# Mamba prelude taken by batch: convolution from PSUM, one tap and the copies on ScalarE, squares in PSUM, inverse root at full width

### What does this kernel compute?

```python
# mod = (silu(c) @ wmod) in six parts; h = layernorm(x) * (1 + ca) + sa
x = x + ga * _L0_attn_ref(h, ...)        # two Mamba layers (the part the change touches)
...
def _mamba_block(x, norm_w, Win, conv_w, conv_b, Wx, Wdt, bdt, A_log, Dp, Wout):
    xn = x * jax.lax.rsqrt(jnp.mean(x * x, axis=-1, keepdims=True) + EPS) * norm_w
    xz = jnp.einsum('bld,ed->ble', xn, Win)
    xc, z = jnp.split(xz, 2, axis=-1)
    h = causal depthwise conv over l, D_CONV = 4 taps (conv_w)
    xc = jax.nn.silu(h + conv_b)
    dBC = jnp.einsum('ble,re->blr', xc, Wx)
    dt, Bm, Cm = jnp.split(dBC, [DT_RANK, DT_RANK + D_STATE], axis=-1)
    delta = jax.nn.softplus(jnp.einsum('blr,er->ble', dt, Wdt) + bdt)
    A = -jnp.exp(A_log)
    deltaA = jnp.exp(delta[..., None] * A)
    BX = (delta * xc)[..., None] * Bm[:, :, None, :]
    hs = jax.lax.associative_scan(_scan_op, (deltaA, BX), axis=1)[1]
    y = jnp.einsum('blen,bln->ble', hs, Cm) + Dp * xc
    return jnp.einsum('ble,de->bld', y * jax.nn.silu(z), Wout)
for i in range(2):
    x = x + _mamba_block(x, norm_w[i], ...)
```

### What was edited?

- The mean square is one 128x512 matmul per chunk with a 128x128 matrix of 1/128, so that it comes out on all partitions; the inverse root is exp(-0.5 ln(v + eps)) on ScalarE at full width. The narrow sums, the square root, the reciprocal and the spreading matmuls go.
- xc of each unit is projected into two neighbouring PSUM banks and stays there. ScalarE makes the last tap (`last_tap`) into `xs`, and VectorE adds the three others from PSUM. The padded tile and its copies go.
- Projections, convolutions and the dBC products are ordered by batch. The copies of dBC move from VectorE to ScalarE.
- The squares of the factors are written to PSUM, over the bank pair of the unit's dt product, and no longer to SBUF (`hs`). `positive(2)`, `positive(3)`, `exponential(2)` and `exponential(3)` stand later in the order.

```diff
--- before.py
+++ after.py
@@ -260,10 +260,8 @@
         flat = sb("flat", [P, NB * NH2 * SEQ])
         flat2 = sb("flat2", [P, NB * NH2 * SEQ])
         drive = flat2[:, :].rearrange("p (r t) -> p r t", r=RING)
-        PADW = NCONV - 1 + SEQ
-        work = sb("work", [P, NH2 * NB * PADW])
-        pad = work[:, :].rearrange("p (m b t) -> p m b t", m=NH2, b=NB)
-        prod = work[:, 0:RING * CH].rearrange("p (r t) -> p r t", r=RING)
+        work = sb("work", [P, RING * CH])
+        prod = work[:, :].rearrange("p (r t) -> p r t", r=RING)
         parts = work[:, 0:NPART * NB * CH // 2].bitcast(BF16).rearrange("p (k b t) -> p k b t", k=NPART, b=NB)
         hs = sb("hs", [P, 3, SEQ])
         xn = hs[:, 0:2, :].rearrange("p m t -> p (m t)")
...
-        MORE_AT = 2
+        DL = (4, 2, 0, 6)
...
@@ -338,7 +333,7 @@
                 if n == 0:
                     sp.wait_ge(b_stored[b], 16)
                 if g == 0:
-                    sp.wait_ge(ms_ready, 1)
+                    sp.wait_ge(normed, NCH)
                 if g == 2:
                     sp.wait_ge(b_stored[NB - 1], 16)
                     sp.wait_ge(dl_ready, NB * NH2)
...
@@ -359,7 +353,6 @@
...
-            pool.wait_ge(conv_done, 4)
...
@@ -400,47 +393,74 @@
         def _(pe):
             for c in range(NCH):
                 pe.wait_ge(squared, c + 1)
-                mm = column_means(pe, T, rs, c, 4)
-            mm.then_inc(ms_ready, 1)
-            pe.wait_ge(rstd_ready, 1)
-            for c in range(NCH):
-                spread_column(pe, T, rstd, c).then_inc(spread_ready, 1)
+                pe.matmul(ps[:, 4 + c, :], T["mean_w"][:, :], rs[:, chunk(c)], start=True, stop=True).then_inc(ms_ready, 1)
             pe.wait_ge(loaded, 112)
-            for c in range(NCH):
-                pe.wait_ge(normed, c + 1)
-                for m in range(4):
-                    if c == 0 and m == 0:
-                        pe.wait_ge(normed, NCH)
-                    if c >= 2:
-                        pe.wait_ge(z_ready, 2 * (c - 1))
-                        pe.wait_ge(xc_copied, 2 * (c - 1))
-                    pe.matmul(ps[:, (c % 2) * 4 + m, :], win[:, m * P:(m + 1) * P], xn[:, chunk(c)],
-                              start=True, stop=True).then_inc(proj_ready, 1)
+
+            def project(b, m, bank):
+
+                for c in range(2):
+                    pe.wait_ge(normed, 2 * b + c + 1)
+                    mm = pe.matmul(ps[:, bank + c, :], win[:, m * P:(m + 1) * P], xn[:, chunk(2 * b + c)],
+                                   start=True, stop=True)
+                mm.then_inc(xc_ready, 1)
+
+            def project_z(c, bank):
+
+                for m in range(NH2):
+                    pe.matmul(ps[:, bank + m, :], win[:, (NH2 + m) * P:(NH2 + m + 1) * P], xn[:, chunk(c)],
+                              start=True, stop=True).then_inc(zp_ready, 1)
+
+            def make_dbc(b, bank):
+
+                for m in range(NH2):
+                    pe.wait_ge(xs_ready, 2 * b + m + 1)
+                    for c in range(2):
+                        mm = pe.matmul(ps[0:ROWS, bank + c, :], wx[:, m, :], xs[:, m, chunk(2 * b + c)],
+                                       start=(m == 0), stop=(m == NH2 - 1))
+                        if m == NH2 - 1:
+                            mm.then_inc(dbc_ready, 1)
+
+            def make_delta(u):
+
+                b, m = divmod(u, NH2)
+                for c in range(2):
+                    mm = pe.matmul(ps[:, DL[u] + c, :], wdt[:, m * P:(m + 1) * P], dbc[0:RK, chunk(2 * b + c)],
+                                   start=True, stop=True)
+                mm.then_inc(dl_ready, 1)
+
+            project(0, 0, 0)
+            project(0, 1, 2)
+            pe.wait_ge(logged, NCH)
+            project_z(0, 4)
+            project_z(1, 6)
+            pe.wait_ge(z_ready, 2)
+            project(1, 0, 4)
+            pe.wait_ge(z_ready, 4)
+            project(1, 1, 6)
+            pe.wait_ge(conv_done, 1)
+            project_z(2, 0)
+            pe.wait_ge(wx_zero, NH2)
+            pe.wait_ge(conv_done, 2)
+            make_dbc(0, 2)
+            pe.wait_ge(z_ready, 6)
+            project_z(3, 0)
+            pe.wait_ge(dt_copied, 2)
+            pe.wait_ge(conv_done, 3)
+            make_delta(0)
+            make_delta(1)
+            pe.wait_ge(conv_done, 4)
+            make_dbc(1, 6)
+            pe.wait_ge(dt_copied, 4)
             pe.wait_ge(z_ready, 8)
-            pe.wait_ge(xc_late, 4)
-            pe.wait_ge(pad_zero, 2 * NH2)
-            for b in range(NB):
-                pe.wait_ge(xs_ready, 2 * b + 2)
-                for c in (2 * b, 2 * b + 1):
-                    for m in range(NH2):
-                        mm = pe.matmul(ps[0:ROWS, c, :], wx[:, m, :], xs[:, m, chunk(c)],
-                                       start=(m == 0), stop=(m == NH2 - 1))
-                    mm.then_inc(dbc_ready, 1)
-                pe.wait_ge(dt_copied, 2 * b + 2)
-                for m in range(NH2):
-                    u = b * NH2 + m
-                    for c in range(2):
-                        mm = pe.matmul(ps[:, (4 + 2 * u + c) % 8, :], wdt[:, m * P:(m + 1) * P],
-                                       dbc[0:RK, chunk(2 * b + c)], start=True, stop=True)
-                    mm.then_inc(dl_ready, 1)
+            make_delta(2)
+            make_delta(3)
             pe.wait_ge(small, 2)
 
-            pe.wait_ge(ab_ready, 2)
...
-                    mm = pe.matmul(ps[:, HT, (b * NTB + k) * NS:(b * NTB + k + 1) * NS], dbc[:, at:at + P], T["ident"][0:ROWS, CROW],
+                    mm = pe.matmul(ps[:, DL[0], (b * NTB + k) * NS:(b * NTB + k + 1) * NS], dbc[:, at:at + P], T["ident"][0:ROWS, CROW],
                                    start=True, stop=True)
             mm.then_inc(ct_ready, 1)
 
...
                     pe.matmul(ps[:, c, :], diag_d[:, m, :], xs[:, m, chunk(2 * b + c)],
                               start=True, stop=False, skip_group_check=True)
 
-            pe.wait_ge(ab_ready, NB * NH2)
-            pe.wait_ge(vmax, NB * NH2)
+            pe.wait_ge(log_step, 4 * len(factors) - 1)
+            start_sum(0, 0)
+            pe.wait_ge(log_step, 4 * len(factors))
             spread_c(0)
-            start_sum(0, 0)
             pe.wait_ge(ct_copied, 1)
...
@@ -506,32 +526,57 @@
         def _(act):
             for c in range(NCH):
                 act.activation(rs[:, chunk(c)], h[:, chunk(c)], ACT.Square).then_inc(squared, 1)
-            act.wait_ge(ms_ready, 1)
-            act.activation(rstd[:, :], ps[:, 4, 0:TOK // P], ACT.Sqrt, bias=T["eps"][:, 0:1]).then_inc(std_ready, 1)
             for c in range(NCH):
-                if c >= 2:
-                    for m in range(NH2):
-                        act.wait_ge(pad_zero, 2 * NH2)
-                        act.wait_ge(proj_ready, 4 * c + 1 + m)
-                        act.activation(pad[:, m, 1, NCONV - 1 + (c - 2) * CH:NCONV - 1 + (c - 1) * CH],
-                                       ps[:, (c % 2) * 4 + m, :], ACT.Copy).then_inc(xc_late, 1)
+                act.wait_ge(ms_ready, c + 1)
+                act.activation(rs[:, chunk(c)], ps[:, 4 + c, :], ACT.Ln, bias=T["eps"][:, 0:1]).then_inc(logged, 1)
+            for c in range(NCH):
+                act.wait_ge(logged, c + 1)
+                act.activation(rs[:, chunk(c)], rs[:, chunk(c)], ACT.Exp, scale=-0.5).then_inc(rstd_ready, 1)
+            act.wait_ge(loaded, 112)
+
+            def last_tap(b, m, bank):
+
+                act.wait_ge(xc_ready, NH2 * b + m + 1)
+                act.activation(xs[:, m, b * SEQ:(b + 1) * SEQ].rearrange("p (a t) -> p a t", a=2), ps[:, bank:bank + 2, :],
+                               ACT.Copy, scale=chan[:, m, TAP + NCONV - 1:TAP + NCONV]).then_inc(tapped, 1)
+
+            def silu_of_z(c, bank):
+
                 for m in range(NH2):
-                    act.wait_ge(proj_ready, 4 * c + 3 + m)
-                    act.activation(silu_z[:, m, chunk(c)], ps[:, (c % 2) * 4 + NH2 + m, :], ACT.Silu)\
-                       .then_inc(z_ready, 1)
-            act.wait_ge(loaded, 112)
-            for b in range(NB):
-                for m in range(NH2):
-                    t = slice(b * SEQ, (b + 1) * SEQ)
-                    act.wait_ge(conv_done, 2 * b + m + 1)
-                    act.activation(xs[:, m, t], xs[:, m, t], ACT.Silu, bias=chan[:, m, CB:CB + 1]).then_inc(xs_ready, 1)
-            act.activation(rate[:, :, :], chan[:, :, AL:AL + NS], ACT.Exp).then_inc(neg, 1)
+                    act.wait_ge(zp_ready, NH2 * c + m + 1)
+                    act.activation(silu_z[:, m, chunk(c)], ps[:, bank + m, :], ACT.Silu).then_inc(z_ready, 1)
+
+            def silu_of_x(b, m):
+
+                t = slice(b * SEQ, (b + 1) * SEQ)
+                act.wait_ge(conv_done, NH2 * b + m + 1)
+                act.activation(xs[:, m, t], xs[:, m, t], ACT.Silu, bias=chan[:, m, CB:CB + 1]).then_inc(xs_ready, 1)
+
```

(138 more changed lines are left out.)

### Where does the old version spend its time?

How to read it: one execution, slowest core, us unless ns; L and a number is a source line. 1 busy time by engine, 2 the same in 40 slices (tenths; PEclk the granted TensorE clock), 3 DMA queues, 4 the chain that set the end, 5 groups by cost and what they waited for, 6 DMA issues and landing times. The chain is left out here.

```text
span 1704.6 us, 23986 instructions
## 1 busy us (share of the span) xinstructions
PE 1393.7 (82%) x8053; PEld 798.1 (47%) x8053; DVE 1128.1 (66%) x1963; ACT 947.5 (56%) x1756; POOL 608.9 (36%) x518
## 2 busy tenths in 40 slices
PE   7819888954888858999988389999999999986593
PEld 6304444522444434555545135554455454445483
DVE  1789999579999845555546377777677677722131
ACT  2467777366777525445535246666666566652351
POOL 1259887038888301000003243333333333301203
PEclk8959999886999979999997579999999899996796
DMA  1025553013555100000002565656565556504462
GB/s 57 5 98 199 185 185 125 14 55 123 187 195 184 53 20 10 1 1 1 1 1 81 188 196 184 193 172 195 170 209 175 174 166 191 151 1 108 140 194 75
DMA packets 123894, 198.70 MB, mean 117 GB/s; under 512 B 16276, under 2 KB 93058, under 8 KB 123645
## 3 DMA queue, kind: packets, MB, share of 16 engines
q1 hardware_dynamic: 122125, 193.49, 35.7%
q0 software_dynamic: 1648, 3.68, 0.7%
HBM read 152.93 MB, written 43.81 MB: 115 GB/s over the span
## 5 line engine op out<-in xcount | busy, mean ns | idle before, releaser
L396 POOL TENSOR_TENSOR m_flat<-m_du,m_brow 128x1024 f32<-128x1024 f32 x128 | 306.6, 2406 | 58.4 <-DVE m_hs L673 43.7
L1632 ACT ACTIVATE l_probT<-ps 128x1024 f32<-128x1024 f32 x256 | 260.8, 1021 | 111.9 <-PE ps L1533 110.7
L673 DVE TENSOR_TENSOR_SCAN m_hs<-ps,m_flat 128x1024 f32<-128x1024 f32 x128 | 291.5, 2278 | 0.0
L1443 POOL TENSOR_TENSOR l_band<-l_band,l_rel 128x512 f32<-128x512 f32 x64 | 67.1, 1049 | 349.9 <-DMA l_band<-rel_rows 349.9
L1669 DVE TENSOR_REDUCE l_seen<-ps 128x1 f32<-128x128 f32 (+2 forms) x192 | 119.5, 622 | 105.8 <-PE ps L1504 105.8
L568 ACT ACTIVATE ps<-m_delta,m_rate 128x1024 f32<-128x1024 f32 x128 | 143.2, 1120 | 78.9 <-DVE m_hs L673 78.6
L460 PE MATMUL ps<-ident,m_hs 128*128 128x128 f32 x512 | 85.3, 290 | 93.7 <-DVE m_hs L673 91.1
L1671 DVE TENSOR_REDUCE l_seen<-ps 128x1 f32<-128x768 f32 (+2 forms) x192 | 118.5, 617 | 55.1 <-PE ps L1504 27.6
L578 ACT ACTIVATE m_turned<-ps,m_c_cols 128x128 f32<-128x128 f32 x512 | 144.4, 363 | 13.1 <-PE ps L460 12.8
L1544 PE MATMUL ps<-l_probT,l_vhead 128*32 128x512 f32 x1024 | 138.9, 615 | 8.7 <-ACT l_probT L1632 4.9
L472 PE MATMUL ps<-m_work,ident 128*128 128x512 f32 x256 | 145.1, 649 | 0.0
(11 more groups left out here) (264 smaller groups left out, 2639.1 us busy)
## 6 DMA issues: line engine op xcount, KB each, us to landing
m_brow<-b_rows SPq DMA_DIRECT2D x128, 512.0 KB, 3.8
l_band<-rel_rows SPq DMA_DIRECT2D x64, 768.0 KB, 5.6
rel_rows<-l_rel SPq DMA_DIRECT2D x64, 514.0 KB, 6.1
e_w<-in_w SPq DMA_DIRECT2D x23, 512.0 KB, 3.4
qk_parts<-p_part SPq DMA_DIRECT2D x9, 512.0 KB, 2.7
l_qs<-qk_parts SPq DMA_DIRECT2D x96, 48.0 KB
l_kl<-qk_parts SPq DMA_DIRECT2D x96, 48.0 KB
l_kr<-qk_parts SPq DMA_DIRECT2D x96, 48.0 KB
```

Source lines behind the costliest of these rows:

```text
L396: pool.tensor_tensor(drive[:, g % RING, :], du[:, m, b * SEQ:(b + 1) * SEQ], brow[:, g % RING, :], ALU.mult)\
L673: dve.tensor_tensor_scan(hs[:, g % 3, :], ps[:, pair:pair + 2, :].rearrange("p a t -> p (a t)"), drive[:, g % RING, :], 0.0, ALU.mult, ALU ...
L1632: act.activation(probT[:, t % NPB, :].rearrange("p (c t) -> p c t", t=CH), ps[:, bank:bank + 2, :], ACT.Exp)\
```

### How fast was the old version?

| | before |
|---|---|
| median of 3 runs | 1713.72 us (1702.76 to 1714.97) |
| profiled execution's own time | 1706.27 us |
| its span | 1704.6 us |
| TensorE busy (matmul) | 1393.7 us, 82% |
| VectorE (DVE) busy | 1128.1 us, 66% |
| ScalarE (ACT) busy | 947.5 us, 56% |
| GpSimd (POOL) busy | 608.9 us, 36% |
| mean granted TensorE clock | 0.903 |

### What did the forecast say?

VectorE was taken to bound most of each layer's prelude. Per layer 8.6 + 8.4 + 4 + 2 less 3 us of overlap is 20 us, 40 for both: 1713.7 - 40 = 1674 us, within 1656 to 1690.

### Faster or slower?

Faster: a run takes 2.7% less time than it did.

| | before | after |
|---|---|---|
| median of 4 runs | 1708.24 us (1700.97 to 1714.97) | 1660.57 us (1660.09 to 1667.37) |
| ratio | | 0.9733, 95% interval 0.9704 to 0.9762 |
| span of the profiled execution | 1704.6 us | 1659.1 us |
| first Square to first scan, layer one | 88.56 us | 66.18 us |
| the same, layer two | 88.33 us | 66.76 us |

What follows compares the result with a forecast made beforehand.

Steps and rivals of the forecast that it cites:

- The mechanism: Second eight factor steps on VectorE: 18.21 us beside GpSimd's products, both engines' operands in SBUF; undisturbed 1.23 us each expected.
- This term: Factor steps beside GpSimd's products: with the square in PSUM, 9.8 us in place of 18.21, giving back 8.4 us per layer.
- The start of the convolution: Start of each prelude: convolution 14 us after the first Square in place of 18.9, 4 us net per layer.
- The reason given first: Convolution's start: by unit it needs one pair of banks and one ScalarE tap, not the projections of two chunks.
- The second reason: Ahead of the convolution: full-width Ln and Exp, a table load and wide mean sums lose 3 us of the earlier start.
- The slow TensorE clock: Ahead of the convolution: wide mean sums run on a slow TensorE clock, part of the 3 us lost.
- Work taken from VectorE: Prelude: copies of xc and of dBC, 2.8 us each group, and four taps of 0.75 us go: 8.6 us per layer.
- The premise: VectorE bounds most of the prelude, working nearly without a gap from the convolution's start at 51.19 us.
- The wait for ScalarE of 4.27 us: Ahead of the second run of factors: the wait goes, about 2 us come back through ScalarE's taps and copies; gain 2 us.
- The strongest way to the other side: ScalarE bounds the prelude, factors stay slow beside GpSimd, new waits about 11 us per layer: 1735 us; over 1% slower: 0.02.
- The second half of that case: Factor steps in the prelude are still slow beside GpSimd, so the 8.4 us expected there would not come.

### Why was the prediction right, and where its terms were not?

The prediction was a gain of 20 us in each layer, 1674 us in all, within 1656 to 1690; the kernel took 1660.57 us (ratio 0.9733, interval 0.9704 to 0.9762), and the two preludes gave 22.4 and 21.6 us. The side and the size were right, but several of the terms were not, and the sum came out because they were off in both directions.

The main cause of the gain, the largest single one, is that the squares of the factors lie in PSUM. With them put back into SBUF, and nothing else, each prelude grew by 10.5 us, which is 21 of the 44 us that the preludes gave, and the eight factor steps that begin beside GpSimd's products took 18.00 us in place of 9.76. The mechanism was in the prediction: a VectorE step that reads two operands from SBUF is held up while GpSimd works there. It was shown from the other side as well: in the kernel before, with GpSimd's products held back, the eight steps took 9.86 us in place of 18.21, though both operands lay in SBUF. The Trainium skill, in "SBUF — State Buffer", section "SBUF: two separate sides", says that VectorE and GpSimd share a pair of ports as an exclusive lock, held for a whole instruction, when the VectorE operation has two SBUF inputs and the GpSimd operation reads SBUF. By these rows of the kernel before the trace agrees in the main:

```profile
100.42 13.21 DVE L656 SCALAR_TENSOR_TENSOR m_flat<-m_hs,m_flat 128x1024 f32<-128x1024 f32 x4
102.66 3.33 POOL L381 TENSOR_TENSOR m_du<-m_delta,m_xs 128x1024 f32<-128x1024 f32 x1
105.94 6.61 POOL L396 TENSOR_TENSOR m_flat<-m_du,m_brow 128x1024 f32<-128x1024 f32 x2
```

The first four of the eight steps took 3.30 us each, and GpSimd's products 3.3 us; the last four, behind GpSimd's last product at 112.55 us, took 5.00 us together. A free step (1.22 us) and a free product (2.32 us, from 4.63 for two with GpSimd held back) one after the other would be 3.54 us, a quarter of a microsecond more than measured.

This term was sized at 8.4 us per layer and measured 10.5. The step that fell short was to look only at the eight steps beside the large products, which gave 8.2 us. In the changed kernel's order four of the other eight run beside GpSimd's small casts and subtractions on 16 partitions: with the squares in SBUF these four took 7.21 us, in PSUM 4.83. That is 0.6 us a step, against 2.1 beside a large product. In the kernel before only two steps stood there (3.67 us for both).

The start of the convolution was put at 14 us after the first Square and came at 13.87 (before: 18.93). The reason given first, one unit's projection and one tap, was right: with the z projections put ahead of xc again it came at 18.26 us, and the prelude grew by 3.9 and 6.5 us. The second reason, that the wide inverse root would take back 3 us, was wrong: with the narrow root put back the convolution came 0.9 us later and the prelude ended 0.4 us later in one layer and level in the other. The slow TensorE clock was expected under the wide mean sums, but they took 3.70 us at a granted clock of 1.00. It came one step later, under the first projections: 5.93 us, at 0.50 for most of them, where the narrow root's run has 3.60 us at 1.00, although its first projection began 2.8 us later.

Work taken from VectorE was counted one for one: 3.0 us of taps, 2.8 us of xc copies and 2.8 us of dBC copies per layer. This was the weakest step. One tap of each unit put back on VectorE added 4.9 us of its work and 1 to 2 us of time; the dBC copies put back added 0.0 to 0.2 us. The xc copies were not tried alone. Between the last convolution and the third factor step VectorE waits for a chain: SiLU and copies on ScalarE, the dt product on TensorE, then Abs, a table load, Exp and Square on ScalarE. The dBC copies placed inside that wait cost at most 0.2 us on VectorE. The premise, that VectorE works nearly without a gap from the convolution on, was already wrong for the kernel before: of 69.63 us it stood still for 10.9, and 4.8 of these were waits for TensorE just ahead of the dBC copies. After the change it stood still for 8.4 of 52.31 us.

The wait for ScalarE of 4.27 us ahead of the second run of factors was to go and half of it to come back. It went, but all of it came back: waits of 3.06 and 2.05 us ahead of the first two factor steps, 5.4 us in all against 5.1 before.

The strongest way to the other side was that ScalarE would bound the prelude and the factors stay slow beside GpSimd. ScalarE's busy time in the first prelude did rise, from 45.25 to 55.33 us of a stretch that shrank to 66.18, and it sets the pace between the last convolution and the third factor step. The second half of that case did not happen, and it would have cost 10.5 us per layer.

The miscounts set each other off: 2.0 us of the wait, 1 to 2 of the taps and 2.6 to 2.8 of the dBC copies did not come, while the factors gave 2.1 us more and the parts below that nobody measured alone 3.7 to 5.4. That the sum of 20 us lies so near the 22.4 and 21.6 is in part luck.

What stays open: the parts measured one at a time sum to 17.0 us in layer one (10.5 for the squares, 3.9 for xc projected ahead of z, 2.0 for the tap, 0.4 for the root, 0.2 for the dBC copies) of 22.4, and to 17.9 of 21.6 in layer two. Where the rest comes from, 5.4 and 3.7 us, is not shown: the xc copies into the padded tile and the new places of the late Abs and Exp were not tried alone, and parts can act together.

### What carries over to other kernels?

Where GpSimd and VectorE work at the same time, look at the VectorE operations with two SBUF operands first: one operand moved to PSUM by the engine that makes it anyway took them from 3.3 back to 1.22 us each beside large GpSimd products, and from 1.8 to 1.2 beside small work on 16 partitions, and sped up GpSimd as well. Before counting work moved off the busiest engine as time, follow the chain of waits as it will be after the move; here 4.9 us of taps was worth 1 to 2 us per layer and 2.8 us of dBC copies at most 0.2. To start a long chain early, give it the first of the products, not the first chunk of all products. When an engine waits less, see whether TensorE stands idle more: part of what the wide root won went into a lower granted clock.

### What did the runs show of the hardware?

- In the kernel after, Ln and then Exp cost two table loads of 1.28 us, at 33.88 and 37.62 us, the second of them between the last Ln and the first Exp. The Trainium skill, "ScalarE: Activation LUTs", section "Table sets: the hidden batching unit", says that one set has both functions and one load is enough; here the profile shows two, so which set gets loaded has to be read from the profile.
- A Square of 128x1024 took about as long to PSUM as to SBUF (1.12 and 1.15 us), and a VectorE step with one operand in PSUM took 1.22 us, the same as with both in SBUF and GpSimd idle (9.86 us for eight). For this operation with two tensor operands the place in PSUM had no price of its own. For one with a single tensor operand it had: the tap of 128x1024 took 0.75 us from SBUF and, in the run with the tap put back on VectorE, 1.27 us from PSUM.
- The narrow and the wide inverse root, 16 columns spread by 16 products against four full-width chunks through Ln and Exp, left preludes within 0.4 us of each other.
- The same eight projection matmuls of 128x512 took 5.93 us behind 4.49 us of TensorE idleness (granted clock 0.50 up to 45.0 us) and 3.60 us where TensorE had been multiplying until just before (granted clock 1.00).
